# Gating the hidden layer of a mixture of experts instead of its output, in a chain of small layers on one core

### What does this kernel compute?

```python
logits = tokens @ gate_w + gate_b              # (2048, 16)
# softmax, the two largest kept, scaled to sum 1; the others' gates are 0
for e in range(16):
    h = silu(tokens @ w1[e]) * (tokens @ w2[e])    # (2048, 128)
    out = out + gate[:, e:e + 1] * (h @ w3[e])     # (2048, 64)
```

### What does the change do?

The second mixture takes the form of the first and third in part. The gates are transposed on TensorE, stored in DRAM, and each unit's row of 512 gates is read back to all 128 partitions by a DMA; GpSimd (three units of four) and VectorE (the fourth) multiply the hidden layer by it. The second layer is two fp32 matmuls per unit that sum over all 16 experts in PSUM, with channels on the partitions; each chunk is copied, transposed back and added to the residual once. First layers use three pairs of banks and run up to 14 units ahead of the second layer. The first four units' second factor is copied by ScalarE and multiplied by GpSimd, beside the routing.

```diff
-    "w2": [("w2_0", P, 256), ("w2_2", P, 256)],
+    "w2": [("w2_0", P, 256), ("w2_2", P, 256), ("w2_1", P, 1024)],
     "m0": [("w1_0", P, 512)],
-    "m1": [("w1_1", P, 2048), ("wu_1", P, 2048), ("w2_1", P, 1024)],
+    "m1": [("w1_1", P, 2048), ("wu_1", P, 2048)],
...
-DIRECT = [1, 3]
+DIRECT = [3]
+TURNED = [0, 1, 2]
...
+        SIDE, BACKLOG, SLOTS, EARLY = 4, 20, 8, 4
+        SECOND_LAG, GATE_LAG = 14, 8
+        side = kvx_mem[:, 0:SIDE * 512].rearrange("p (a c) -> p a c", a=SIDE)
+        hidden = kvx_mem[:, SIDE * 512:(SIDE + BACKLOG) * 512].rearrange("p (a c) -> p a c", a=BACKLOG)
+        gates = big[:, 512:512 + SLOTS * 512].rearrange("p (a c) -> p a c", a=SLOTS)
+        gate_columns = rk[:, :, :].rearrange("p t e -> p (t e)").rearrange("p (h e t) -> p h e t", h=2, t=HALF)
+        gate_rows = qC[:, 0:2, :]
+        gate_store = nc.dram_tensor("gate_store", (2, P, P), fp32, kind="Internal").ap()
...
+        def gated_by_vec(j):
+
+            return j % 4 == 3
+
+        def gated(j):
+
+            by = gated_by_vec(j)
+            return S["gated_vec" if by else "gated_pool"], sum(gated_by_vec(a) == by for a in range(j + 1))
+
+        def hidden_made(k):
+
+            return (S["hidden_pool"], k + 1) if k < EARLY else (S["hidden_vec"], k - EARLY + 1)
+
+        def gate_slot_in(j):
+
+            return gate_in[j % SLOTS], 16 * (j // SLOTS + 1)
+
+        def summed(m, c):
+
+            return TURNED.index(m) * chunks + c
...
+            sp.wait_ge(S["gates_in"], 1)
+            sp.dma_start(gate_store.rearrange("h q p -> q h p"), gate_rows).then_inc(S["gates_stored"], 16)
+            sp.wait_ge(S["gates_stored"], 16)
+            for j in range(chunks * units[1]):
+                c, e = j // units[1], j % units[1]
+                if j >= SLOTS:
+                    sp.wait_ge(*gated(j - SLOTS))
+                row = gate_store[c // 2, 8 * e + 4 * (c % 2), :]
+                everywhere = bass.AP(row.tensor, row.offset, [[0, P], [1, 512]])
+                sp.dma_start(gates[:, j % SLOTS, :], everywhere).then_inc(gate_in[j % SLOTS], 16)
...
+            def gated_units():
+
+                for k in range(EARLY):
+                    pool.wait_ge(S["act_out"], first_unit[1] + k + 1)
+                    pool.wait_ge(S["up_copied"], k + 1)
+                    nc.gpsimd.tensor_tensor(hidden[:, k, :], side[:, k % SIDE, :], hidden[:, k, :], ALU.mult)\
+                        .then_inc(S["hidden_pool"], 1)
+                for j in range(chunks * units[1]):
+                    if not gated_by_vec(j):
+                        pool.wait_ge(*hidden_made(j))
+                        pool.wait_ge(*gate_slot_in(j))
+                        nc.gpsimd.tensor_tensor(hidden[:, j % BACKLOG, :], hidden[:, j % BACKLOG, :],
+                                                gates[:, j % SLOTS, :], ALU.mult).then_inc(S["gated_pool"], 1)
...
-                for k in range(N + LAG + 1):
-                    n = first_unit[m] + k
-                    if k == N - 5:
-                        high(f"ln{2 * m + 2}", 0)
-                    if k == N - 3:
-                        high(f"ln{2 * m + 2}", 1)
-                    if k < N:
-                        act.wait_ge(S["h_out"], n + 1)
-                        if n >= DEPTH:
-                            act.wait_ge(S["second_out"], n - DEPTH + 1)
-                        nc.scalar.activation(g[:, n % DEPTH, :], bank[k % 2][:, :], ACT.Silu, scale=1 / WSCALE)\
-                            .then_inc(S["act_out"], 1)
-                    if HIGH_LAG <= k < N + HIGH_LAG:
-                        n -= HIGH_LAG
-                        act.wait_ge(S["weighted"], n + 1)
-                        nc.scalar.activation(gh[:, n % DEPTH, :], gw[:, n % DEPTH, :], ACT.Copy)\
-                            .then_inc(S["unit_high"], 1)
+                for k in range(N):
+                    act.wait_ge(S["h_out"], first_unit[m] + k + 1)
+                    pair = 2 * (k % 3)
+                    if k < EARLY:
+                        nc.scalar.activation(hidden[:, k, :], bank[pair + 1][:, :], ACT.Copy, scale=1 / WSCALE)\
+                            .then_inc(S["up_copied"], 1)
+                    if k >= SIDE:
+                        act.wait_ge(*hidden_made(k - SIDE))
+                    nc.scalar.activation(side[:, k % SIDE, :], bank[pair][:, :], ACT.Silu, scale=1 / WSCALE)\
+                        .then_inc(S["act_out"], 1)
+                    if k % units[m] == units[m] - 2 and k > units[m]:
+                        copy_out(m, k // units[m] - 1)
+                high(f"ln{2 * m + 2}", 0)
+                high(f"ln{2 * m + 2}", 1)
+                copy_out(m, chunks - 1)
...
-            low_pieces_in(8, 12)
+            low_pieces_in(8, 10)
...
+                if m == 1:
+                    for h, ((_, Ex, _, _, _), d) in enumerate(zip(A, D)):
+                        dve.wait_ge(S["vec_step"], steps[0] - 1 + h)
+                        V.tensor_tensor(gate_columns[:, h].rearrange("p e t -> p t e"), Ex, bc(d[2], E), ALU.mult)\
+                            .then_inc(S["gates_ready"], 1)
+                    return
...
-            def weigh_pair(j):
-
-                c, e, pair, gates = pair_parts(j)
-                dve.wait_ge(S["second_out"], first_unit[1] + j + 2)
-                tiles = pair[:, :].rearrange("p (e t c) -> p e t c", e=2, c=C)
-                if e == 0:
-                    V.tensor_tensor(tiles[:, 0], tiles[:, 0], gates[:, 0], ALU.mult)
-                    V.tensor_tensor(fx[:, 0:4, :], tiles[:, 1], gates[:, 1], ALU.mult).then_inc(S["pair_weighed"], 1)
-                else:
-                    V.tensor_tensor(tiles, tiles, gates, ALU.mult).then_inc(S["pair_weighed"], 1)
...
             def gated_units(m):
                 U, N, n0 = units[m], chunks * units[m], first_unit[m]
-                for k in range(N + LAG + 2):
+
+                def product(k):
+
+                    dve.wait_ge(S["act_out"], n0 + k + 1)
+                    if k >= BACKLOG:
+                        dve.wait_ge(S["second_out"], n0 + k - BACKLOG + 1)
+                    V.scalar_tensor_tensor(hidden[:, k % BACKLOG, :], side[:, k % SIDE, :], 1 / WSCALE,
+                                           bank[2 * (k % 3) + 1][:, :], ALU.mult, ALU.mult)\
+                        .then_inc(S["hidden_vec"], 1)
+
+                def gate(j):
+
+                    dve.wait_ge(*hidden_made(j))
+                    dve.wait_ge(*gate_slot_in(j))
+                    V.tensor_tensor(hidden[:, j % BACKLOG, :], hidden[:, j % BACKLOG, :], gates[:, j % SLOTS, :],
+                                    ALU.mult).then_inc(S["gated_vec"], 1)
+
+                def residual(c):
+
+                    dve.wait_ge(S["acc_T"], summed(m, c) + 1)
+                    t = slice(4 * c, 4 * c + 4)
+                    V.tensor_tensor(res[:, t, :], bank[6 + c % 2][:, 256:512].rearrange("p (t c) -> p t c", c=C),
+                                    res[:, t, :], ALU.add).then_inc(S["acc_in"], 1)
+
+                dve.wait_ge(S["gates_T"], 2)
+                V.tensor_copy(gate_rows, bank[7][:, 0:256].rearrange("p (h q) -> p h q", h=2))\
+                    .then_inc(S["gates_in"], 1)
+                back = SECOND_LAG + U + 5
+                for k in range(EARLY, N + GATE_LAG):
                     if k < N:
-
-                        dve.wait_ge(S["act_out"], n0 + k + 1)
-                        V.scalar_tensor_tensor(gw[:, (n0 + k) % DEPTH, :], g[:, (n0 + k) % DEPTH, :], CSCALE / WSCALE,
-                                               bank[2 + k % 2][:, :], ALU.mult, ALU.mult).then_inc(S["weighted"], 1)
-                    j = k - LAG - 1
-                    if j >= 0 and j % 2 == 0:
-                        if j > 0 and j % U == 0:
-                            close_chunk(j // U - 1)
-                        if j < N:
-                            weigh_pair(j)
-                    if j >= 1 and j % 2 == 1:
-                        add_pair(j - 1)
-                    if LAG + U + 2 <= k < LAG + U + 6:
-                        if k == LAG + U + 2:
-                            dve.wait_ge(S["out_added"], added_before(m) + U)
-                        early_norm(k - LAG - U - 2)
-                    if LAG + 2 * U + 2 <= k < LAG + 2 * U + 22:
-                        if k == LAG + 2 * U + 2:
-                            dve.wait_ge(S["out_added"], added_before(m) + 2 * U)
-                        early_norm(k - LAG - 2 * U + 2)
-                    if k == LAG + 2 * U + 25:
+                        product(k)
+                    if k >= GATE_LAG and gated_by_vec(k - GATE_LAG):
+                        gate(k - GATE_LAG)
+                    if k in (back, back + U):
+                        residual((k - back) // U)
+                    if k == back + 1:
+                        dve.wait_ge(S["acc_in"], summed(m, 0) + 1)
+                        for step in range(4):
```

(115 more changed lines are left out.)

117 lines of the change are left out of this document (41 added, 76 removed).

### Where does the old version spend its time?

The page is one execution under the profiler, slowest core; times in us unless marked ns, Lnnn a source line. Parts: engine busy times, 40 slices in busy tenths (PEclk is TensorE's granted clock), DMA queues, the critical chain, the costliest instruction groups (busy, mean ns, idle before and its releaser), DMA issues.

```text
span 440.8 us, 8998 instructions
## 1 busy us (share of the span) xinstructions
PE 356.3 (81%) x3356; PEld 204.3 (46%) x3356; DVE 375.1 (85%) x1287; ACT 212.7 (48%) x396; POOL 118.7 (27%) x126
## 2 busy tenths in 40 slices
PE   7879988869987477999999988903699597089994
PEld 3347443435775333666666655601344231046663
DVE  3987788899997688799999997788866978788997
ACT  2483455224103224888887764400355343039993
POOL 4000020100000000888888770000000017404442
PEclk9998999989999688999999999965799885589998
DMA  8900000000000000000000000000000001000000
GB/s 325 405 8 1 0 3 0 4 1 1 0 0 1 1 0 1 1 3 4 1 1 3 2 2 1 2 0 0 1 1 0 2 3 26 20 1 1 14 15 24
DMA packets 2938, 9.73 MB, mean 22 GB/s; under 512 B 592, under 2 KB 1232, under 8 KB 2768
## 3 DMA queue, kind: packets, MB, share of 16 engines
q1 hardware_dynamic: 1376, 5.23, 3.1%
q10 hardware_dynamic: 1008, 3.42, 1.9%
q0 software_dynamic: 512, 0.53, 0.5%
HBM read 8.63 MB, written 0.52 MB: 21 GB/s over the span
## 4 chain that ended last, share of the span: by engine, by line
PE 30%; DVE 22%; issue 4%; ACT 2%; POOL 1%; DMA 1%; DVEq 0%; ACTq 0%
PE bank L1481 8%; PE bank L1482 7%; PE bank L1512 6%; DVE both L964 6%; PE bank L1418 2%; DVE hx L1348 2%; DVE rs L1326 2%; PE bank L1878 2%; PE bank L1876 2%; DVE rs L1346 2%; POOL kvx_mem L389 1%; PE bank L1538 1%; DVE bst L677 1%; DVE xn L700 1%; DVE xn L702 1%
## 5 line engine op out<-in xcount | busy, mean ns | idle before, releaser
L361 POOL TENSOR_TENSOR kvx_mem<-kvx_mem 128x512 f16<-128x512 f32 x64 | 74.2, 1163 | 100.1 <-ACT kvx_mem L496 100.1
L1418 PE MATMUL bank<-xs 128*128 128x512 f16 x185 | 52.1, 442 | 37.1 <-DVE bst L677 35.7
L1512 PE MATMUL bank<-w_high,kvx_mem 128*128 128x64 f16 x768 | 60.0, 193 | 4.5 <-POOL kvx_mem L361 1.8
L1512 PEld LDWEIGHTS bank<-w_high,kvx_mem 128*128 128x128 f16 x768 | 52.6, 98 | 16.6 <-POOL kvx_mem L371 3.4
L1512 PE MATMUL bank<-w_low,kvx_mem 128*128 128x64 f16 x768 | 59.8, 193 | 0.0
L1481 PE MATMUL bank<-xs,w_high 128*128 128x512 f16 x128 | 50.1, 391 | 3.3 <-DVE kvx_mem L1018 2.7
L1512 PEld LDWEIGHTS bank<-w_low,kvx_mem 128*128 128x128 f16 x768 | 49.2, 98 | 7.3
L1418 PEld LDWEIGHTS bank<-xs 128*128 128x128 f16 x185 | 19.9, 111 | 66.1 <-DVE bst L677 37.4
L1482 PE MATMUL bank<-xs,w_low 128*128 128x512 f16 x128 | 50.0, 391 | 0.0
L1018 DVE SCALAR_TENSOR_TENSOR kvx_mem<-kvx_mem,bank 128x512 f32<-128x512 f32 x64 | 43.6, 683 | 4.9 <-ACT kvx_mem L491 3.9
L491 ACT ACTIVATE kvx_mem<-bank 128x512 f32<-128x512 f32 x64 | 38.1, 596 | 19.0 <-PE bank L1482 18.9
(11 more groups left out here) (359 smaller groups left out, 746.8 us busy)
## 6 DMA issues: line engine op xcount, KB each, us to landing
kvx_mem<-in_m SPq DMA_DIRECT2D x1, 2560.0 KB, 13.7
pack_l<-in_l ACTq DMA_DIRECT2D x1, 898.5 KB, 18.7
kvx_mem<-in_m SPq DMA_DIRECT2D x1, 768.0 KB, 18.6
pack_c<-in_c ACTq DMA_DIRECT2D x1, 648.0 KB, 5.8
pack_l<-in_l SPq DMA_DIRECT2D x1, 586.5 KB, 15.5
pack_x<-in_x SPq DMA_DIRECT2D x1, 512.0 KB, 5.5
pack_half<-in_half ACTq DMA_DIRECT2D x1, 512.0 KB, 7.8
pack_c<-in_c ACTq DMA_DIRECT2D x1, 512.0 KB, 14.1
```

Of the source, the lines that this page charges most:

```text
L361: nc.gpsimd.tensor_tensor(gl[:, n % DEPTH, :], gw[:, n % DEPTH, :], gh[:, n % DEPTH, :], ALU.subtract).then_inc(S["unit_low_pool"], 1)
L1418: T.matmul(bank[unused][:, :], xs[:, 0:P], xs[:, 0:512], start=True, stop=True)
L1512: mm = T.matmul(out_bank[:, at + 64 * t:at + 64 * t + 64], part[:, n % DEPTH, P * t:P * t + P], w[f"w2_{m}"][:, 64 * un:64 * un + 64], sta ...
```

### What were the times without the change?

| | |
|---|---|
| three runs | 442.5 us median (441.62 to 444.39) |
| profiled execution, span from first to last instruction | 440.8 us, mean granted clock 0.907 |
| TensorE, VectorE, ScalarE, GpSimd busy over the span | 81%, 85%, 48%, 27% |
| from 165.0 to 172.4 us, the routing: TensorE, VectorE busy | 6.19 us, 6.70 us, clock 0.80 |
| from 172.4 to 265.1 us, the loop: TensorE, VectorE, ScalarE, GpSimd busy | 88.80, 87.61, 72.29, 74.82 us, clock 1.00 |
| VectorE's product of one unit (L1018), median | 0.686 us |
| ScalarE's silu of one unit (L491), mean | 0.596 us |

### What happened to the run time?

Slower: a run takes 2.0% more time than it did.

| | before | after |
|---|---|---|
| runs, median | 442.39 us | 451.11 us (449.91 to 452.92) |
| ratio, 95% interval | | 1.0205 (1.0176 to 1.0233) |
| profiled execution, span | 440.8 us | 448.3 us |
| second MoE: channel copy (ScalarE) to convolution (TensorE, the row x24 of the chain) | 163.14 to 272.90, 109.8 us | 162.03 to 281.38, 119.4 us |

The stage begins 1.1 us earlier after the change; between profiles of kernels whose code up to there is the same, that start moved between 161.8 and 163.7 us, so the length of the stage says more than single spans. The stage is 9.6 us longer.

A forecast was written before the change was run, and what follows sets the result against it. TensorE was to set the pace: from 175.4 us, 57 x 0.86 + 64 x 0.48 + 1.5 = 81.2, ending at 256.6; 265.1 - 257.2 + 1.0 = 9 saved, plus 1 for smoother running, gave 432.5 us, range 428 to 439.

The forecast's parts named there:

- The fp32 second layer costs 0.48 us a unit: Second MoE loop on TensorE: fp32 second layer replaces 0.47 us by 0.48 per unit, so the pitch is 1.34 us.
- TensorE does about seven units beside the routing: Front of the loop: three bank pairs and ScalarE's copies let TensorE reach about seven units by 175.4 us, not two.
- The gates' way is hidden behind 14 units: Transpose, copy, store, load, with two landings of about 1.8 us: backlog hides them, first gate near 179 us.
- The broadcasts as the danger: Rival: 64 gate broadcasts land one behind another at 1.8 us, loop 115 us, kernel about 470; slower by over 1%: 0.09.
- The ends: Outside the loop: four-tile statistics save 0.5 us, two dropped setup weight pieces 0.5; copy, turn back and sum take about 1.6.
- The sum itself: Whole gain: loop end 256.6 us, overlap may give back 2; 265.1 - 257.2 + 1.0 = 9, plus 1 for smoother running.

### Why the prediction of 432.5 us was wrong: a change of the array's shape in every unit, and GpSimd in the routing's way

The forecast was 9 to 10 us faster; the kernel became 8.7 us slower (451.1 against 442.4). The main cause is the pace of TensorE: a unit took 1.55 us where 1.34 was forecast and where the old form took 1.33. Over the 50 units in which first and second layers alternate that is an excess of 10 to 11 us over the old pace (the old form itself slowed a little toward its end, to 1.36 us on average over as many units). GpSimd's multiplies beside the routing cost another 3 us of the stage, and the stretch behind the loop grew by 1. The stage grew by 9.6 in all, so the rest, some 5 us, is what the change does save at the two ends; that part is worked out, not measured by itself.

- **The fp32 second layer costs 0.48 us a unit.** This is the step that failed. It was read from a stage in which TensorE does two units' second layers in a row, counted from the first fp32 record, where the array already had their shape, and carried over to a loop that does one unit at a time. The matmuls themselves take 0.43 us; the other 0.05 of the 0.48 was half of the way back. What is paid besides is not by the unit but by the change from the whole array (128 by 128, the first layers) to half of its columns (128 by 64, the second layer) and back, 0.26 us in every unit. It was shown in four ways. Two units at a time brought the pitch to 1.42 us, four to 1.36 (0.86 + 0.43 + 0.26 over the number of units). With the second layer in fp16 but still 64 columns wide 0.23 us stayed. With fp16 weights padded by zeros to 128 columns the gap went and the unit took 1.08 us, although the array works twice as long on the second layer. With fp32 weights padded in the same way the unit took 1.73 us, all of it in matmuls, so the change of type costs nothing that shows. The padding takes away both the other shape and the running side by side of a unit's two halves; which of these the gap belongs to stays open. The old form never changed shape in its loop: its sixteen small matmuls had the tokens as 128 stationary columns. The Trainium skill says it in "TensorEngine Tiling (Array Packing)", Key Properties: changing the tiling mode, not just the tile, drains the engine. The traces agree, at 0.23 to 0.26 us for the way there and back. The price stood in the trace of the kernel before, in the same mixture that the forecast was read from, at a place where the fp32 matmuls follow one over the whole array directly:

```profile
67.50 0.59 PE L1490 MATMUL bank<-cT,pack_half 128*128 128x512 f16 x2
68.02 1.08 PE L1538 MATMUL bank<-kvx_mem,pack_w 128*64 128x256 f32 x8
69.04 0.39 PE L1481 MATMUL bank<-xs,w_high 128*128 128x512 f16 x1
```

Two starts 0.216 apart from 67.50 leave the array free at 67.93; up to 69.04 it is 1.11 us for two units, of which 0.86 are matmuls. The other 0.25 would have given 0.43 + 0.25 = 0.68 us for one unit at a time, and a pitch of 1.54.
- **TensorE does about seven units beside the routing.** It did six, behind which the transposes of the gates stand in its order, and then idled for 3.8 us, because the routing took 11.0 us in place of 6.7. Four operations of VectorE that read two tensors in SBUF took some 1.27 us each while GpSimd multiplied the first four units' hidden layers. With GpSimd kept waiting until the routing's end they took 0.24 each again, the routing 6.9 us and the kernel 449.3 us; the stage was 3.1 us shorter. The forecast took GpSimd's time from a loop in which VectorE mostly read PSUM, and didn't ask what VectorE would do beside it. The Trainium skill ("SBUF — State Buffer", Who interferes with whom) says that a VectorE instruction with two SBUF inputs contends with a GpSimd instruction that reads SBUF, and that one with at most one SBUF input doesn't, outside VectorE's modes that use two ports. The traces agree: the small operations wait about one multiply each (1.27 us), and the product, whose second input is in PSUM, kept its 0.68 us. What may be that exception shows too: a scaling step with a single input of 128x8 fp32 took 1.19 us beside a multiply of GpSimd and 0.17 without one.
- **The gates' way is hidden behind 14 units.** The store landed in the 1.8 us forecast, but the broadcasts, issued eight in a row, did not: the first fifteen took 3.1 to 7.3 us each (no run has one alone), and GpSimd's first gate multiply was at 181.7 us, not 179, and VectorE's first at 185.2. After the idle stretch TensorE's matmuls started 0.43 us apart for 5 us, at the lower clock level. These two delays lie side by side: with matmuls in the idle stretch the clock stayed up and the kernel took 450.7 us, no shorter by more than its uncertainty, because the gates weren't there: VectorE's broadcast, the fourth, took 4.9 us.
- **The broadcasts as the danger.** The rival that was feared, 64 landings one behind another and 470 us, didn't happen. With 56 of the 64 broadcasts left out the kernel took 451.6 us, and the pitch stayed 1.55.
- **The ends.** The stage began 1.1 us earlier, where the two weight pieces dropped from the setup were to give 0.5 (between like kernels its start moves as much by itself, so it isn't shown that they did it). VectorE's gate multiplies, forecast at 0.65 us, took 1.16 in the median beside GpSimd's; in the kernel after that cost little, as TensorE set the pace up to the last unit, but where TensorE was made faster VectorE's gate multiplies and normalization steps set the pace toward the end. And the stretch behind the loop was to be 0.5 us shorter, as its statistics cover four tiles and not eight; it became 1.0 us longer. The statistics did shrink, from 1.1 to 0.6 us, but 14 matmuls that only keep TensorE busy now begin behind the loop's last transposes, at 272.0 us, and ScalarE's six copies that wait behind them end at 278.9 and hold up the normalized tokens. That is read from the traces and tested by no run.
- **The sum itself.** The end of the loop was forecast at 256.6 us, with 1.6 behind it and up to 2 given back by overlap. That makes 258.2 without the overlap and 256.2 with it, and the sum uses 257.2 without a word on how much overlap it takes. The last second-layer matmuls were in fact over at 271.2 us.

So the idea that PSUM takes over the sum was sound in what it saved on VectorE and ScalarE (VectorE 375.1 to 360.1 us, ScalarE 212.7 to 179.7 us busy), but those weren't what the loop waited for. With both mendings (two units at a time, GpSimd after the routing) the kernel takes 442.2 us, ratio 0.999 (0.996 to 1.002): the change's own arithmetic then breaks even. Only where the second layer becomes cheaper on TensorE as well does it win: with fp16 matmuls and GpSimd after the routing it takes 435.1 us, and with these matmuls padded to the whole array 428.9 us, ratio 0.972 (0.969 to 0.975). These kernels round to fp16 once more than the kernel before, and what that rounding would give the old form was not measured.

### What carries over to other kernels?

When a matmul's price is taken from another stage, look at what stands before and behind it there: here the same fp32 matmuls cost 0.43 us a unit in a row, 0.56 two units at a time and 0.69 one at a time, since the array's shape changed around them. Either keep one shape in a loop, by padding if what the padding adds is less than the change costs (in fp16 it added 0.11 us and took away 0.23, in fp32 it added 0.43 and took away 0.26), or change it once for several units. And before work is moved to GpSimd, list what VectorE does in the same stretch: operations with two SBUF inputs waited for GpSimd's, and so did a short scaling step with one, while the product with an input in PSUM didn't. So a routing or a normalization is the wrong neighbour.

### What did the runs show of the hardware that had not been expected?

- A change between a 128 by 128 and a 128 by 64 matmul and back costs 0.26 us with fp32 and 0.23 us with fp16 on the narrow side; a change between fp16 and fp32 at one shape shows no gap at all (1.73 us a unit, eight starts 0.216 apart).
- Two matmuls of 64 columns that write the two halves of the partitions run side by side: in 64 columns a unit's four fp32 records start in pairs, each pair within 0.01 us and the pairs 0.216 apart, so 0.108 on average, and in 128 columns 0.216 apart; for fp16 the matmuls start 0.047 apart on average in 64 columns and 0.108 in 128. That is half the array time, and for fp16 still the slower choice when it is entered for one unit (1.20 against 1.08 us); for fp32 it is the quicker one (1.55 against 1.73).
- About 160 GB/s of broadcasts into SBUF slowed no engine by themselves, as far as these runs show: GpSimd's gate multiply had a median of 1.27 us with and without them, and TensorE's pitch stayed 1.55. VectorE's gate multiply did fall from 1.16 to 0.69 us in the median without them, but every one of these that fell beside none of GpSimd's took 0.68 or 0.69, and those beside one took up to 1.76 in both kernels.
- VectorE's operations beside GpSimd's multiply of 128x512 fp32 (1.27 us): two-input ones of 128x128 took 1.27 us each in place of 0.24, a single-input scaling step of 128x8 1.19 in place of 0.17, and the product with one input in PSUM its usual 0.68.
- A stretch of 3.8 us without matmuls was followed by 5 us at the lower clock level (1.2 GHz, starts 0.43 apart), and 17 matmuls in it kept the level of 2.4 GHz, yet the kernel gained nothing measurable by it, as another chain of the same length lay beside it.
